# Two-direction ConvLSTM scans: the rounding of the x rows moves from VectorE to ScalarE

## The edit

`split_hi`, with its waits, leaves VectorE's program and enters ScalarE's: three calls ahead of the loop, and one per row between the second direction's last sigmoid and the wait for its cell. `tensor_copy` becomes `activation(..., ACT.Copy)`. The last rows, which have no row to round, are peeled off ScalarE's loop now, not off VectorE's.

```diff
--- before.py
+++ after.py
@@ -745,6 +745,16 @@
                     act.wait_ge(h_hi[d][0], 1)
                     act.wait_ge(cells[d], 1)
 
+                def split_hi(t, r):
+
+                    act.wait_ge(x_in[r], 16 * t - 16 * r + 32)
+                    if not (isinstance(t, int) and t < 2):
+
+                        for d in range(2):
+                            act.wait_ge(x_spread[d][r], (t - r) * (SPREAD // 2))
+                            act.wait_ge(x_lo[d], t - 1)
+                    nc.scalar.activation(inner(x_rows(r, slice(0, K))), wide(xf[0:K, r, :]), ACT.Copy).then_inc(x_hi, 1)
+
                 def state(row, d):
 
                     return hs[near[d]:near[d] + C, bass.ds(row, 1), :].rearrange("p a n -> p (a n)")
@@ -761,7 +771,10 @@
                     f = far[d]
                     nc.scalar.activation(inner(xh[f:f + C, d, s, LO, :]), wide(state(row, d)), ACT.Copy).then_inc(h_copy[d], 1)
 
-                def step(k, first=False, last=False):
+                for r in range(3):
+                    split_hi(r, r % 2)
+
+                def step(k, more=2, first=False, last=False):
                     for s in range(2):
                         for d in range(2):
                             n, f = near[d], far[d]
@@ -780,14 +793,17 @@
                             if some:
                                 copy_state(row, 1 - d, slot)
                             nc.scalar.activation(gate_o[f:f + C, d, :], ps[d][1][f:f + C, :], ACT.Sigmoid).then_inc(sig_o[d], 1)
+                            if d == 1 and s < more:
+                                split_hi(2 * k + (s + 3), 1 - s)
                             act.wait_ge(cells[d], 2 * k + (s + 2))
                             for j, part in enumerate(parts):
                                 nc.scalar.activation(tanh_c[f:f + C, j, 0:PART], cell[f:f + C, part],
                                                      ACT.Tanh).then_inc(tanhs[d], 1)
                 step(0, first=True)
-                with act.Fori(1, H // 2 - 1) as k:
+                with act.Fori(1, H // 2 - 2) as k:
                     step(k)
-                step(H // 2 - 1, last=True)
+                step(H // 2 - 2, more=1)
+                step(H // 2 - 1, more=0, last=True)
 
             @block.vector
             def _(dve):
@@ -814,17 +830,7 @@
                     for i, first in enumerate((*h_hi[d], h_lo[d], h_copy[d], sig_if[d], sig_o[d])):
                         nc.vector.memset(begun[:, 6 * d + i:6 * d + i + 1], 0.0).then_inc(first, 1)
 
-                def split_hi(t, r):
-
-                    dve.wait_ge(x_in[r], 16 * t - 16 * r + 32)
-                    if not (isinstance(t, int) and t < 2):
-
-                        for d in range(2):
-                            dve.wait_ge(x_spread[d][r], (t - r) * (SPREAD // 2))
-                            dve.wait_ge(x_lo[d], t - 1)
-                    nc.vector.tensor_copy(inner(x_rows(r, slice(0, K))), wide(xf[0:K, r, :])).then_inc(x_hi, 1)
-
-                def step(k, more=2, last=False):
+                def step(k, last=False):
                     for s in range(2):
                         for d in range(2):
                             n, f = near[d], far[d]
@@ -839,8 +845,6 @@
                             dve.wait_ge(added[d], 2 * k + (s + 1))
                             nc.vector.tensor_tensor(cell[f:f + C, :], keep[n:n + C, :], ps[d][1][n:n + C, :], ALU.add
                                                     ).then_inc(cells[d], 1)
-                            if d == 1 and s < more:
-                                split_hi(2 * k + (s + 3), 1 - s)
                             dve.wait_ge(sig_o[d], 2 * k + (s + 2))
                             row = 2 * k + s if d == 0 else k * -2 + (H - 1 - s)
                             whole = hs[n:n + C, bass.ds(row, 1), :].rearrange("p a n -> p (a n)")
@@ -853,12 +857,9 @@
                                 nc.vector.memset(begun[:, 12:13], 0.0)
                                 nc.vector.tensor_copy(half(xh[n:n + C, d, 1 - s, HI, :], DVE_HALF), whole[:, parts[DVE_HALF]].rearrange("p (b w) -> p b w", b=HB)
                                                       ).then_inc(h_hi[d][DVE_HALF], 1)
-                for r in range(3):
-                    split_hi(r, r % 2)
-                with dve.Fori(0, H // 2 - 2) as k:
+                with dve.Fori(0, H // 2 - 1) as k:
                     step(k)
-                step(H // 2 - 2, more=1)
-                step(H // 2 - 1, more=0, last=True)
+                step(H // 2 - 1, last=True)
```

## What the kernel has to compute

```python
def step(carry, xr):                      # one row of the image, (8, 48, 64)
    h, c = carry
    inp = jnp.concatenate([xr, h], axis=1)
    gates = lax.conv_general_dilated(inp, w_mid, (1,), 'SAME', dimension_numbers=dn) + b[None, :, None]
    i, f, g, o = jnp.split(gates, 4, axis=1)
    c2 = jax.nn.sigmoid(f) * c + jax.nn.sigmoid(i) * jnp.tanh(g)
    h2 = jax.nn.sigmoid(o) * jnp.tanh(c2)
    return ((h2, c2), h2)
...
hs_f = _convlstm_scan(xr, w_f[:, :, 1, :], b_f, reverse=False)
hs_b = _convlstm_scan(xr, w_b[:, :, 1, :], b_b, reverse=True)
```

## Where the time went without the edit

| | |
|---|---|
| Time, median of 3 | 2055.23 us (2053.42 to 2057.43) |
| The profiled execution's own time | 2048.24 us |
| Its span | 2046.5 us |
| Busy over the span | PE 81%, VectorE 67%, ScalarE 55%, GpSimd 31% |
| Busy from 940 to 1370 us (in the second scan) | PE 377.8, VectorE 369.4, ScalarE 350.2, GpSimd 246.6 of 430 us |
| ScalarE line 756, idle before it | 81.6 us, of which 80.1 ended by VectorE line 849 |
| VectorE line 825 (the x cast) | 128 times, median 719 ns, no idle before it outside the start |

### One profiled run, no edit

One profiled execution on the slowest core, in us unless ns is written; L12 is line 12 of the kernel. 1 busy time (PEld: TensorE's weight loads), 2 busy tenths in 40 slices (PEclk: granted clock), 3 DMA queues, 4 the chain that ended last, 5 costly groups with the idle time before them and its releaser, 6 DMA issues. The chain is left out here.

```text
span 2046.5 us, 45706 instructions
## 1 busy us (share of the span) xinstructions
PE 1660.6 (81%) x15282; PEld 984.2 (48%) x15282; DVE 1374.5 (67%) x2690; ACT 1121.2 (55%) x2209; POOL 636.4 (31%) x577
## 2 busy tenths in 40 slices
PE   6979238888888888507888888888817999999998
PEld 5545125555555555105555555555303455555555
DVE  5538958888888888466888888888654333333424
ACT  1115218888888887345888888888652222222220
POOL 2010025555555554214555555555100000000000
PEclk9999769999999999858999999999857999999999
DMA  1759357666666664756666666666481010110100
GB/s 63 250 202 216 99 130 108 106 107 108 107 106 107 107 106 71 141 162 109 106 108 107 106 107 108 107 106 107 79 186 40 18 34 18 33 34 18 34 19 26
DMA packets 132285, 199.71 MB, mean 98 GB/s; under 512 B 28528, under 2 KB 47824, under 8 KB 131920
## 3 DMA queue, kind: packets, MB, share of 16 engines
q1 hardware_dynamic: 132176, 198.08, 51.5%
HBM read 73.72 MB, written 37.75 MB: 54 GB/s over the span
## 5 line engine op out<-in xcount | busy, mean ns | idle before, releaser
L719 PE MATMUL gates_l<-xh_l,w_l 128*112 128x512 f32 x3072 | 800.1, 409 | 124.4 <-ACT xh_l L756 124.1
L719 PEld LDWEIGHTS gates_l<-xh_l,w_l 128*112 128x112 f32 x3072 | 502.3, 176 | 422.0 <-issue 286.8
L683 POOL TENSOR_TENSOR xh_l<-hs,xh_l 48x512 fp32r<-48x512 f32 x252 | 299.7, 1189 | 444.3 <-ACT xh_l L756 444.3
L692 POOL TENSOR_TENSOR xh_l<-xf_l,xs_l 48x512 fp32r<-48x512 f32 x256 | 306.4, 1197 | 46.9 <-DVE xs_l L825 46.5
L1270 PE MATMUL b_dw<-b_hid,b_diag 32*32 32x512 f32 x9120 | 316.1, 603 | 0.0
L719 PE MATMUL gates_l<-xc_l,w_l 128*112 128x512 f32 x512 | 165.0, 404 | 137.7 <-DMA xc_l<-xs_l 131.6
L1270 PEld LDWEIGHTS b_dw<-b_hid,b_diag 32*32 32x32 f32 x9120 | 188.3, 103 | 117.2 <-issue 50.3
L849 DVE TENSOR_TENSOR hs<-gate_o_l,tanh_c_l 48x256 f32 (+1 forms) x512 | 193.3, 416 | 73.9 <-ACT tanh_c_l L785 70.1
L785 ACT ACTIVATE tanh_c_l<-cell_l 48x256 f32<-48x256 f32 x512 | 158.1, 343 | 98.3 <-DVE cell_l L840 98.3
L775 ACT ACTIVATE gate_if_l<-gates_l 112x512 f32<-112x512 f32 x256 | 151.1, 590 | 104.0 <-PE gates_l L719 100.9
L1338 ACT ACTIVATE b_h<-b_dw,b_bias_r 128x512 f32<-128x512 f32 x64 | 40.5, 683 | 287.2 <-PE b_dw L1270 287.2
(11 more groups left out here) (148 smaller groups left out, 1411.0 us busy)
## 6 DMA issues: line engine op xcount, KB each, us to landing
xc_l<-xs_l SPq DMA_DIRECT2D x512, 99.0 KB, 3.0
xh_l<-xs_l SPq DMA_DIRECT2D x512, 66.0 KB, 2.4
xf_l<-rows SPq DMA_DIRECT2D x256, 96.0 KB, 2.2
hs<-rows SPq DMA_DIRECT2D x32, 384.0 KB, 8.7
rows<-hs SPq DMA_DIRECT2D x32, 384.0 KB, 4.9
xr<-in_x_rows SPq DMA_DIRECT2D x24, 256.0 KB, 2.7
xc<-in_x_cols SPq DMA_DIRECT2D x24, 256.0 KB, 3.0
mixed<-stage SPq DMA_DIRECT2D x24, 256.0 KB, 2.9
```

Source lines behind the costliest of these rows:

```text
L683: pool.tensor_tensor(inner(xh[n:n + C, d, 1 - s, LO, :]), whole, inner(xh[n:n + C, d, 1 - s, HI, :]).bitcast(F32), ALU.subtract).then_inc( ...
L692: pool.tensor_tensor(inner(xh[f:f + C, d, s, HI, :]), wide(xf[f:f + C, s, :]), inner(x_rows(s, slice(f, f + C))).bitcast(F32), ALU.subtrac ...
L719: return nc.tensor.matmul(ps[d][m][0:K, :], w[:, d, q, m, :], padded(tile)[:, :, lo:lo + W], start=first, stop=last)
```

## On the chip

| | before | after |
|---|---|---|
| Time, median | 2055.23 us | 2067.3 us |
| The profiled execution's own time | 2048.24 us | 2066.2 us |
| Its span | 2046.5 us | 2064.2 us |
| VectorE busy | 1374.5 us | 1284.9 us |
| ScalarE busy | 1121.2 us | 1189.1 us |

The account below looks back on a forecast made before the run. The prediction took the chain cell, tanh, product, rounding, matmul as the bound. Per row 0.36 us lost less 0.25 regained gives 0.11; times 122 is 13.4 us, so 2055.2 becomes about 2069 us, range 2058 to 2080.

Parts of the forecast that it names:

- The path: Both recurrences: TensorE idles 0.50 us per direction for ScalarE's rounding, which waits for VectorE's product, which follows the tanh.
- no new wait for the x data: Steady loops: x data is loaded and spread early enough that the moved copy brings no new wait there.
- a moved instruction's price isn't its busy time: VectorE's x cast, second direction: removing it was said to save about 0.25 us per row, not its 0.72 us.
- The gain of 0.25 us per row from removing the cast: Second direction: product began 0.75 us after its tanh with the cast, 0.50 us in the direction without.
- The tanh's delay of 0.36 us: ScalarE, second direction: a 0.63 us copy against 0.31 us of idle time starts the tanh 0.36 us later.
- The sum: Per row, second direction: 0.36 us lost, 0.25 regained, product 0.11 us later; over 122 casts 13.4 us.
- The way to the other side: ScalarE's copy takes only 0.45 us, product 0.07 us early, kernel about 2047 us; chance of faster 0.08.

## Review

### Why the prediction held, and which of its terms were mis-sized

The main cause: the row's path runs through ScalarE's tanh of the second direction, and a 0.62 us copy placed directly ahead of it delays it by 0.25 us, while the cast taken off VectorE had cost that path only 0.15 us. The measured row became 0.10 us longer (8.170 to 8.275 us), and 122 such rows, the steady part of the two scans, make 12.7 us; the medians differ by 12.1. With the copy cut to half its columns, and nothing else changed, the kernel took 2043.26 us, faster than before; with no cast on either engine it took 2035.87 us. So removing the cast was worth having, and the copy's length is what took more back.

- **The path, held.** I had argued that TensorE waits for the rounded state, this for VectorE's product, and that for the tanh. In the changed kernel TensorE's mean wait went from 0.50 to 0.55 us per direction, ended by the same instruction, the rounding on ScalarE. Row and product moved together: the product's start by +0.098 us and the row by +0.104 with the change, both by -0.150 us with the cast cut to one element. That no new wait for the x data would come held too: the matmuls on that data waited 0.0 us from 1010 to 1360 us.
- **That a moved instruction's price isn't its busy time, held.** VectorE lost 89.6 us of work and the kernel got slower. With the x row cast on ScalarE and a cast of the same shape on VectorE as well, the row was 8.270 us, against 8.275 us without the second cast: VectorE's price is hidden as soon as the tanh is the later one.
- **The gain of 0.25 us per row from removing the cast, mis-sized.** It measured 0.15 us (8.170 to 8.020 with the cast cut to one element). The failed step is the 0.50 us from tanh to product: I read it in the first direction and used it for the second, where it is 0.59 to 0.60 us in the steady rows of the changed kernel and of the ones with half the copy and with no cast. The second direction's product stands behind a longer register instruction of VectorE's sequencer (94 to 105 ns against 57 to 71).
- **The tanh's delay of 0.36 us, mis-sized.** It measured 1.142 - 0.893 = 0.25 us, counted from the start of the last sigmoid. I had started the copy 0.02 us behind the recorded end of the sigmoid. In the changed kernel the sigmoid is recorded from 1204.04 to 1204.63 and the copy starts at 1204.53, 0.10 us before that end, as in every row of the steady part; the copy took 0.62 us, as estimated from the state's copy (0.63). The overlap isn't the same for every pair: the tanh behind the copy starts 0.02 us after the copy's recorded end. The Trainium skill, on its page "Perfetto Trace Analysis", section "DVE / Act Engine Instruction (TENSOR_ADD, Activation, etc)", says that the reported end is the acknowledgement of the last write, and that the next instruction may begin to fetch its data before that. The sigmoid and the copy agree with that, by these 0.10 us.
- **The sum, held because the two errors cancel.** -0.25 + 0.36 = +0.11 was predicted, and -0.15 + 0.25 = +0.10 is what the two terms measured, as did the row. The gain was put 0.10 us too high and the delay 0.11 us too high. That the total came out at 2067.3 us against 2069 is therefore in part luck.
- **The way to the other side, rightly put.** I had named a copy of 0.45 us as what would make the kernel faster, at 2047 us. The full copy takes 0.62 us; one of 0.41 us gave 2043.26 us. The Trainium skill, on its page "VectorE: DVE Perf Modes", section "⚠️ The TRN2 errata — SBUF-src ops pay a fixed extra latency per instruction", gives 224 cycles plus one per element of a partition (where no faster mode applies) at 1.2 GHz for ScalarE from SBUF to SBUF. An estimate from that page is 613 ns for 512 columns and 400 ns for 256. The traces show 622 and 406 ns, within 2%. The copy of 112 partitions took no longer than the state's copy of 48, 631 ns.
- **The start of the scans, not considered.** ScalarE now rounds the third x row ahead of its first sigmoid, and that row's data comes late. In the kernel before VectorE waited for that data too (13.8 us in the second scan), but ScalarE's first sigmoid did not stand behind it. From the issue of the weights' load to the second row's first matmul the two scans together take 2.5 us longer after the change; with the first three rows put back on VectorE they got shorter by 1.4 us. So this is a small part. The kernel with these rows put back took 2077.11 us; its row was longer, 8.324 us, for a reason that stays open.

In the trace of the second scan after the change, that start reads as follows; the copy waits for its load, and the first sigmoid stands behind it in ScalarE's order:

```profile
948.89 0.63 ACT L756 ACTIVATE xs_l<-xf_l 112x512 fp32r<-112x512 f32 x1 [13.53 <-DMA xf_l<-rows]
949.43 0.58 ACT L788 ACTIVATE gate_if_l<-gates_l 112x512 f32<-112x512 f32 x1
```

### What to carry to other kernels

Before moving work to the engine with the lower busy share, look at the idle window at the very place where it will stand. Here ScalarE was idle 45% of the span and 19% inside the scan (350.2 of 430 us busy), but ahead of this tanh only for 0.30 us. A 0.62 us copy there delayed the tanh by 0.25 us, one of 0.41 us by 0.03. No run put the copy at another place in ScalarE's order. Price the removal by how much earlier the next instruction on the path could start and not by the instruction's busy time, and read each distance in the very instance that the change touches: a distance from the twin direction was off by 0.1 us, as much as the whole effect, though shapes and durations were the same. Measure from start to start, since one instruction can begin before the recorded end of the one ahead, as the copy did here by 0.10 us.

### What the runs showed that was not expected

- From the start of the tanh to the product on VectorE it takes 0.49 to 0.50 us in the first direction and 0.59 to 0.60 in the second, in the kernels with no full cast between, with the same shapes and the same duration of the first half of the tanh (0.35 us).
```profile
L853 DVEq FUSED_REGOPS  x496: 57/57/105, 301.8 to 1461.9; - x166
```

- The kernel with the first three rows back on VectorE has the same loop on VectorE as the changed one and a longer row (8.324 against 8.275 us), with 0.2 us of idle time ahead of the cell in every second row of the second scan, and 0.1 us more ahead of the second direction's output product in every second row of the first. The 0.05 us over 122 rows are 6 of the 10 us between their medians; the rest, and the cause, stay open.
- The cast that was taken off VectorE is slow because GpSimd is at work beside it. In the kernel before all 122 casts in the loops start while GpSimd forms the x remainder (line 692); they take 0.70 to 0.73 us, and each ends 0.29 us after GpSimd's instruction. The six ahead of the loops start with GpSimd idle and take 0.42 to 0.43 us. With the cast on both engines, four of VectorE's casts, in the last rows of the scans, start with GpSimd idle too, and take 0.43 us at the same place of the row. A cast ahead of the second loop, and one in it:

```profile
933.63 0.43 DVE L825 CAST xs_l<-xf_l 112x512 fp32r<-112x512 f32 x1 [13.83 <-DMA xf_l<-rows]
...
1201.84 1.20 POOL L692 TENSOR_TENSOR xh_l<-xf_l,xs_l 48x512 fp32r<-48x512 f32 x1
...
1202.60 0.72 DVE L825 CAST xs_l<-xf_l 112x512 fp32r<-112x512 f32 x1
```

At 0.43 us the cast would end at 1203.03, ahead of the 1203.20 at which the tanh lets the product start. So its price of 0.15 us per row hangs on GpSimd's instruction; this is worked out from these rows, and no run tests it.
